# Two attention and feed-forward blocks on one core: weights split inside step 0, eight buffer pairs in the last stage

## What was changed

The 15 weight tiles are taken in the order of their first use. Two are split in step -2, behind the sums of the first layer norm; the other 13 are split one by one between the units of step 0, with their loads issued around it; the first state is set at the end of step 0. TensorE waits for two weights before step -1 and for all before step 1. The order tables are new: a few places of TensorE in A, and all five lists of B. In the last stage there are eight buffer pairs instead of four, made of tiles that pass B no longer needs; the bias is computed directly in the row layout of that stage, so its store and reload are gone; the reloads of hb are issued on the scalar engine's queue, those of x3 and the stores by the sync engine, each reload two places behind.

```diff
     "B": {
-        "PE": {0: "q0 x", 1: "p3.2 p3.3 x m1", 2: "x", 3: "y3 x k0", 4: "x", 5: "yT0 x", 6: "yT1",
...
+        "PE": {1: "x", 2: "p3.2 p3.3 x", 4: "x y3 q0 x k0 x x", 5: "yT0 x", 6: "yT1 p0.0 x m1", 7: "x",
...
+WEIGHTS = [W_DOWN_Q, W_KV, W_PROJ, W_F, U_F, W_I, U_I, W_G, U_G, W_O, U_O, W_BQ, W_BK, W_BV, W_BO]
+FIRST_WEIGHTS, RAW = 2, 6
+SPLIT_AT = {5 + 3 * (k - FIRST_WEIGHTS): k for k in range(FIRST_WEIGHTS, NW)}
+LOAD_AT = {8 + 3 * (k - RAW - FIRST_WEIGHTS): k for k in range(RAW + FIRST_WEIGHTS, NW)}
...
-XC = 4
+XC, C_LAG, H_LAG = 8, 2, 2
...
-        x_c = (x_in, x_res, xn, tok)
-        h_c = (x_new[:, :, :],) + tuple(gate[:, g, :, :].rearrange("p k (a c) -> p (k a) c", c=C) for g in range(3))
+        x_c = [a[:, 4 * i:4 * i + 4, :].bitcast(F32) for a in (ks, qs) for i in range(4)]
+        h_c = [probs[:, 2 * i:2 * i + 2, :].rearrange("p a (b c) -> p (a b) c", c=C) for i in range(4)] + \
+            [x_in[:, :, :], xn[:, :, :], h_in[:, :, :], v_next[:, :, :, :].rearrange("p b h d -> p b (h d)")]
...
             sp.dma_start(col[:, :], cols).then_inc(small_loaded, 16)
-            for i in range(NW):
-
-                if i >= 6:
-                    sp.wait_ge(w_low, i - 5)
-                sp.dma_start(gate[:, (i % 6) // 2, i % 2, :], wts[i]).then_inc(w_raw[i % 6], 16)
+
+            def load_weights(k):
+
+                if k >= RAW:
+                    sp.wait_ge(w_low, k - RAW + 1)
+                sp.dma_start(gate[:, k % RAW // 2, k % 2, :], wts[WEIGHTS[k]]).then_inc(w_raw[k % RAW], 16)
...
+                    if ph.shared and b0 == 0 and u in LOAD_AT:
+                        load_weights(LOAD_AT[u])
+                if ph.shared and b0 == -2:
+                    for k in range(FIRST_WEIGHTS):
+                        load_weights(k)
+                if ph.shared and b0 == -1:
+                    for k in range(FIRST_WEIGHTS, RAW + FIRST_WEIGHTS):
+                        load_weights(k)
...
             load_bo()
 
+            x3_c, out_c = rows(x3_dram), rows(out)
+            wait(sp, pass_b, "scores_full", NB - 1, UA)
+            wait(sp, pass_b, "x_stored", XC, 0)
+            wait(sp, pass_b, "ho_stored", XC, 0)
+            for i in range(XC):
+                sp.dma_start(x_c[i], x3_c[i]).then_inc(c_loaded[i], 16)
...
+            for i in range(4, XC):
+                sp.dma_start(h_c[i], h_rows[i]).then_inc(c_loaded[i], 16)
+            wait(sp, pass_b, "pv_done", NB - 1, GROUPS * NQ)
+            for i in range(4):
+                sp.dma_start(h_c[i], h_rows[i]).then_inc(c_loaded[i], 16)
...
-            wait_freed(sp, Bank("B", NB), None, *BIAS)
-            x3_c, h_rows, out_c = rows(x3_dram), rows(hb_dram), rows(out)
-            for i in range(XC):
-                sp.dma_start(x_c[i][:, :, :], x3_c[i]).then_inc(c_loaded[i], 16)
-                sp.dma_start(h_c[i], h_rows[i]).then_inc(c_loaded[i], 16)
-                if i == 0:
-                    sp.dma_start(tokens(bias_dram)[0], c_bias[:, :, :]).then_inc(bias_stored, 16)
-                    sp.wait_ge(bias_stored, 16)
-                    sp.dma_start(c_bias[:, :, :], rows(bias_dram)[0]).then_inc(bias_loaded, 16)
+            def next_x(t, i):
+                sp.wait_ge(out_stored[i], 16 * t + 16)
+                sp.dma_start(x_c[i], x3_c[XC * t + (XC + i)]).then_inc(c_loaded[i], 16)
 
             def store_c(t, last=False):
                 for i in range(XC):
                     sp.wait_ge(sum_c, XC * t + (i + 1))
-                    sp.dma_start(out_c[XC * t + i], x_c[i][:, :, :]).then_inc(out_stored[i], 16)
-                    if not last:
-                        sp.dma_start(h_c[i], h_rows[XC * t + (XC + i)]).then_inc(c_loaded[i], 16)
-                        sp.wait_ge(out_stored[i], 16 * t + 16)
-                        sp.dma_start(x_c[i][:, :, :], x3_c[XC * t + (XC + i)]).then_inc(c_loaded[i], 16)
+                    sp.dma_start(out_c[XC * t + i], x_c[i]).then_inc(out_stored[i], 16)
+                    if not last and i >= C_LAG:
+                        next_x(t, i - C_LAG)
...
+            def next_h(t, i):
+                act.wait_ge(sum_c, XC * t + (i + 1))
+                act.dma_start(h_c[i], h_rows[XC * t + (XC + i)]).then_inc(c_loaded[i], 16)
...
+                            if use == "lx2" and ph.shared and b0 == -2:
+                                for k in range(FIRST_WEIGHTS):
+                                    split_weights(k)
+                    if ph.shared and b0 == 0:
+                        if u in SPLIT_AT:
+                            split_weights(SPLIT_AT[u])
+                        if u == UA - 1:
+                            first_state(0)
+                            dve.wait_ge(S["c_low"], 1)
...
-            pe.wait_ge(w_low, NW)
...
+                    at = 2 * i + b
+                    blk = slice(at, T, TB) if by_rows else slice(at * P, at * P + P)
...
+                if ph.shared and b0 == -1:
+                    pe.wait_ge(w_low, FIRST_WEIGHTS)
+                if ph.shared and b0 == 1:
+                    pe.wait_ge(w_low, NW)
```

More of the change, by code:

```diff
@@ L111 @@
     "B": {
[16 rows of a table removed]
-               41: "hst"},
-    },
-}
[16 rows of a table added]
+    },
+}
+WEIGHTS = [W_DOWN_Q, W_KV, W_PROJ, W_F, U_F, W_I, U_I, W_G, U_G, W_O, U_O, W_BQ, W_BK, W_BV, W_BO]
+FIRST_WEIGHTS, RAW = 2, 6
+SPLIT_AT = {5 + 3 * (k - FIRST_WEIGHTS): k for k in range(FIRST_WEIGHTS, NW)}
+LOAD_AT = {8 + 3 * (k - RAW - FIRST_WEIGHTS): k for k in range(RAW + FIRST_WEIGHTS, NW)}
 BIAS = ["bias0", "bias1"]
 FULL_STEPS = (2, NB - 2)
-XC = 4
+XC, C_LAG, H_LAG = 8, 2, 2
 BANKED = ["xT0", "xT1", "lat", "q0", "kv", "k0", "q1", "k1", "v0", "v1", "m0", "m1", "m2", "m3", "y0", "y1", "y2", "y3",
@@ L248, in build @@
         hb_dram = nc.dram_tensor("hb_dram", (NB, T, C), F32, kind="Internal").ap()
-        bias_dram = nc.dram_tensor("bias_dram", (1, T, C), F32, kind="Internal").ap()
         scratch = nc.dram_tensor("scratch", (4, 3, D, 8, T), BF16, kind="Internal").ap()
@@ L314, in build @@
         c_start, bo_loaded = sem("c_start"), sem("bo_loaded")
-        bias_stored, bias_loaded = sem("bias_stored"), sem("bias_loaded")
         c_loaded = [sem(f"c_loaded{i}") for i in range(XC)]
@@ L320, in build @@
         v_heads = [v_sb[:, :, g, 0:4 * VW].rearrange("p b (h d) -> p b h d", d=VW) for g in range(GROUPS)]
-        x_c = (x_in, x_res, xn, tok)
-        h_c = (x_new[:, :, :],) + tuple(gate[:, g, :, :].rearrange("p k (a c) -> p (k a) c", c=C) for g in range(3))
+        x_c = [a[:, 4 * i:4 * i + 4, :].bitcast(F32) for a in (ks, qs) for i in range(4)]
+        h_c = [probs[:, 2 * i:2 * i + 2, :].rearrange("p a (b c) -> p (a b) c", c=C) for i in range(4)] + \
+            [x_in[:, :, :], xn[:, :, :], h_in[:, :, :], v_next[:, :, :, :].rearrange("p b h d -> p b (h d)")]
+        h_rows = rows(hb_dram)
         block = ctx.enter_context(nc.Block())
@@ L450, in _ @@
             load_bo()
+            x3_c, out_c = rows(x3_dram), rows(out)
[4 more added lines that the diff above has]
+                sp.dma_start(x_c[i], x3_c[i]).then_inc(c_loaded[i], 16)
+            wait(sp, pass_b, "ln_x", NB - 1, LN_OPS)
+            wait(sp, pass_b, "x2_stored", NB - 1, 16)
+            wait(sp, pass_b, "high_e", NB - 1, 2)
+            wait(sp, pass_b, "v_moved", NB - 1, GROUPS)
+            for i in range(4, XC):
[3 more added lines that the diff above has]
+                sp.dma_start(h_c[i], h_rows[i]).then_inc(c_loaded[i], 16)
             wait(sp, pass_b, "x_stored", NB - 1, 16)
             wait(sp, pass_b, "ho_stored", NB - 1, 16)
-            wait(sp, pass_b, "ln_x", NB - 1, LN_OPS)
-            wait(sp, pass_b, "ln_a", NB - 1, LN_OPS)
-            wait_freed(sp, Bank("B", NB), None, *BIAS)
-            x3_c, h_rows, out_c = rows(x3_dram), rows(hb_dram), rows(out)
-            for i in range(XC):
-                sp.dma_start(x_c[i][:, :, :], x3_c[i]).then_inc(c_loaded[i], 16)
-                sp.dma_start(h_c[i], h_rows[i]).then_inc(c_loaded[i], 16)
-                if i == 0:
-                    sp.dma_start(tokens(bias_dram)[0], c_bias[:, :, :]).then_inc(bias_stored, 16)
-                    sp.wait_ge(bias_stored, 16)
-                    sp.dma_start(c_bias[:, :, :], rows(bias_dram)[0]).then_inc(bias_loaded, 16)
+            def next_x(t, i):
+                sp.wait_ge(out_stored[i], 16 * t + 16)
+                sp.dma_start(x_c[i], x3_c[XC * t + (XC + i)]).then_inc(c_loaded[i], 16)
             def store_c(t, last=False):
@@ L468, in store_c @@
                     sp.wait_ge(sum_c, XC * t + (i + 1))
-                    sp.dma_start(out_c[XC * t + i], x_c[i][:, :, :]).then_inc(out_stored[i], 16)
-                    if not last:
-                        sp.dma_start(h_c[i], h_rows[XC * t + (XC + i)]).then_inc(c_loaded[i], 16)
-                        sp.wait_ge(out_stored[i], 16 * t + 16)
-                        sp.dma_start(x_c[i][:, :, :], x3_c[XC * t + (XC + i)]).then_inc(c_loaded[i], 16)
```

(48 more changed lines are left out.)

## What the kernel has to compute

```python
x = x + attn_a(layernorm(x))          # latent 128, one k/v head for 16 q heads, causal
x = x + ffn(layernorm(x))
x = x + attn_b(layernorm(x))          # 16 heads, causal
x = x + ffn(layernorm(x))

def ffn(x):                           # x: (T, B, I)
    def step(c, xt):
        ft = sigmoid(xt @ wf.T + c @ uf.T + bf)
        it = sigmoid(xt @ wi.T + c @ ui.T + bi)
        gt = tanh(xt @ wc.T + c @ uc.T + bc)
        return ft * c + it * gt, None
    c_final, _ = lax.scan(step, broadcast(in_c), x)
    return tanh(x @ wo.T + c_final @ uo.T + bo)
```

## Baseline

| what | value |
|---|---|
| median of 3 runs | 4441.65 us (4437.75 to 4444.85) |
| the profiled execution | 4442.3 us |
| its span in the profile | 4440.6 us |
| TensorE (PE) busy | 4104.4 us, 92% |
| VectorE (DVE) busy | 3427.9 us, 77% |
| ScalarE (ACT) busy | 2531.7 us, 57% |
| GpSimd (POOL) busy | 1769.6 us, 40% |
| HBM read, written | 286.53 MB, 178.26 MB |

### One profiled run, no edit

How to read it: one execution, slowest core, us unless ns; L and a number is a source line. 1 busy time by engine, 2 the same in 40 slices (tenths; PEclk the granted TensorE clock), 3 DMA queues, 4 the chain that set the end, 5 groups by cost and what they waited for, 6 DMA issues and landing times.

```text
span 4440.6 us, 112726 instructions
## 1 busy us (share of the span) xinstructions
PE 4104.4 (92%) x29072; PEld 2675.6 (60%) x29072; DVE 3427.9 (77%) x11788; ACT 2531.7 (57%) x5027; POOL 1769.6 (40%) x3727
## 2 busy tenths in 40 slices
PE   4999999999999999996899999999999999999920
PEld 2566666666666666665466666666666666666520
DVE  6888888888888888873787888887788788888522
ACT  2666666666566656652466666566566566656511
POOL 2333333333333333332444444444444444444224
PEclk8999999999999999998899999999999999999965
DMA  3222222222222222321544444444444444444258
GB/s 90 81 81 74 79 87 84 79 76 79 81 84 84 76 80 76 89 68 51 136 118 123 120 127 112 123 126 114 126 123 115 122 120 124 114 122 117 59 199 279
DMA packets 358523, 468.12 MB, mean 105 GB/s; under 512 B 54304, under 2 KB 307232, under 8 KB 358432
## 3 DMA queue, kind: packets, MB, share of 16 engines
q1 hardware_dynamic: 358432, 467.07, 36.2%
HBM read 286.53 MB, written 178.26 MB: 105 GB/s over the span
## 4 chain that ended last, share of the span: by engine, by line
PE 86%; issue 6%; ACT 2%; DVE 2%; POOL 2%; DMA 1%; SPq 0%; ACTq 0%; POOLq 0%; DVEq 0%
PE ps_w L934 40%; PE ps_y L1025 14%; PE ps_max L998 12%; PE ps_exp L1010 12%; PE ps_w L950 6%; ACT probs L655 1%; PE ps_w L1050 1%; DVE rest L808 0%; DVE ps_max L790 0%; ACT parts L616 0%; ACT y_raw L660 0%; POOL x_in L588 0%; POOL xn L588 0%; PE ps_w L983 0%; ACT xT_h L605 0%
## 5 line engine op out<-in xcount | busy, mean ns | idle before, releaser
L790 DVE CUSTOM_DVE_ANT_0 ps_max<-ps_max,neg_mask 128x512 f32<-128x512 f32 (+3 forms) x4096 | 1930.1, 513 | 521.4 <-PE ps_max L998 513.3
L514 POOL TENSOR_SCALAR_AFFINE_SELECT probs<-probs 128x128 f32<-128x128 f32 (+2 forms) x2816 | 1004.8, 364 | 2177.3 <-ACT probs L655 2153.8
L655 ACT ACTIVATE probs<-ps_exp 128x512 f32<-128x512 f32 (+1 forms) x2816 | 1457.7, 558 | 404.7 <-PE ps_exp L1010 293.1
L998 PE MATMUL ps_max<-ks,qs 96*128 96x512 bf16 (+3 forms) x4096 | 973.7, 305 | 38.3 <-DVE row_max L790 22.2
L1010 PE MATMUL ps_exp<-qs,ks 98*128 98x512 bf16 (+3 forms) x4096 | 941.9, 302 | 8.5 <-ACT probs L655 5.2
L1025 PE MATMUL ps_y<-probs,v_sb 128*32 128x512 f32 (+3 forms) x8192 | 701.7, 443 | 10.3 <-POOL probs L514 10.1
L998 PEld LDWEIGHTS ps_max<-ks,qs 96*128 96x128 bf16 x4096 | 348.3, 98 | 440.5 <-DVE row_max L790 199.3
L1010 PEld LDWEIGHTS ps_exp<-qs,ks 98*128 98x128 bf16 x4096 | 349.4, 98 | 383.1 <-ACT probs L655 143.5
L790 DVE DVE_READ_ACCUMULATOR2_ANT row_max<- 128x1 f32 x4096 | 578.5, 141 | 0.0
L667 ACT ACTIVATE gate<-ps_w,col 128x512 f32<-128x512 f32 x384 | 263.8, 687 | 549.7 <-PE ps_w L934 549.7
L1025 PEld LDWEIGHTS ps_y<-probs,v_sb 128*32 128x32 f32 x8192 | 195.0, 109 | 293.6 <-issue 172.6
(11 more groups left out here) (104 smaller groups left out, 6483.3 us busy)
## 6 DMA issues: line engine op xcount, KB each, us to landing
scratch<-parts SPq DMA_DIRECT2D x576, 128.0 KB
qs<-scratch SPq DMA_DIRECT2D x256, 192.0 KB, 3.0
qs<-scratch SPq DMA_DIRECT2D x256, 128.0 KB, 3.0
x_dram<-x_new SPq DMA_DIRECT2D x64, 512.0 KB, 3.7
ks<-scratch SPq DMA_DIRECT2D x128, 192.0 KB, 3.4
x_in<-x_dram SPq DMA_DIRECT2D x40, 512.0 KB, 4.7
x_res<-x_dram SPq DMA_DIRECT2D x40, 512.0 KB, 4.2
x_in<-x SPq DMA_DIRECT2D x32, 512.0 KB, 3.8
```

What stands on the lines that cost most here:

```text
L514: pool.affine_select(out=pr, in_=pr, compare_op=ALU.is_ge, fill=0.0, base=0, pattern=[[0, k], [1, P]], channel_multiplier=-1).then_inc(S[" ...
L655: act.activation(probs[:, P_AT[u], 0:used], ps_exp[:, E_AT[u], 0:used], ACT.Exp)\
L790: ins = dve.tensor_tensor_reduce(out=bank, in0=bank, in1=neg_mask[:, T - width:T], scale=1.0, scalar=LOWEST, op0=ALU.add, op1=ALU.max, acc ...
L998: ins = pe.matmul(bank, qs[0:ROWS, 4 * g + j, qb * P:(qb + 1) * P], ks[0:ROWS, 4 * g if ph.shared else 4 * g + j, 0:width], start=True, st ...
```

## Measured

Change in run time: -0.47%.

The changed kernel takes 4419.54 us (median; 4417.34 to 4425.10), the kernel before 4441.65 us: a ratio of 0.9953, 95% interval 0.9940 to 0.9966. That is 22 us faster, where 35 were forecast. The profiled execution spans 4417.8 us, before 4440.6.

What follows compares the result with a forecast made beforehand. The prediction took VectorE's weight splits and state to delay the start, TensorE to fill pass B and DMA queues to bound the last stage; -12, zero and -23 summed to -35 us: 4407 us, range 4388 to 4424.

Steps and rivals of the forecast that it cites:

- The start: Start of the kernel: first transposes near 17 us, 17 earlier, with 5 us given back in step 0; net -12 us.
- Pass B: Steady pass B: TensorE busy 996.6 us of 1000, so a new order has little to win; counted as zero.
- The danger named in the prediction: Pass B: if the new order makes TensorE wait 1.6 us in each of 32 steps, 51 us lost, time 4458 us.
- The last stage: After hb's last store: DMA queues bound; 158 us plus 3 for bias rows and 5 for the last chain, 166; net -23.
- the early loads are not hidden: Last stage: sync engine still issues the early loads behind hb's last store, so all 50.3 MB move after it.
- the ceiling: Last stage: full DMA share taken as 338 GB/s; eight pairs without bias round trip reach about 0.94, 318 GB/s, 158 us.

## Afterwards

### Why the prediction was right in direction and range, and wrong in its terms

The main cause of the measured 22 us is a last stage that became 52.4 us shorter, of which new order lists of pass B took back 37 to 39 us; an earlier start gave 7 to 8.

**The start, forecast at -12, was -7 to -8.** The first transposes did come 18 us earlier (15.94 us after, 34.03 before); the forecast had 17. What was under-counted is what the moved weight splits and the first state cost in step 0. The first store of pass A comes only 8.4 us earlier (139.06 us, before 147.47), so 9.7 us were given back where 5 were allowed. The waits of TensorE (who waited for whom: us in all, times, longest) name a part of the cause: in the changed kernel, from 40 to 140 us,

```profile
PE ps_max L1048 <- DVE row_max L833: 17.3, 24, 3.3
```

and in the kernel before, in the same part of the program, 58 to 150 us,

```profile
PE ps_max L998 <- DVE row_max L790: 9.8, 20, 2.0
```

With 13 splits and the first state between VectorE's row maxima, TensorE waits 7.5 us longer for the buffers that these free. Other waits became shorter: from the first transposes to the first store TensorE's idle time grew by 4.0 us only, and its busy time by 5.8 (88.62 us for the 463 matmuls, before 82.86), which no run explains. Two runs confirm the size of the net gain: the kernel with the new start and the new last stage took 4380.4 us, the one with the new last stage alone 4388.4.

**Pass B, forecast at zero, was +37: this step failed.** The prediction said that TensorE was busy 996.6 us of 1000 and that a new order had little to win. That bounds a gain and says nothing of a loss. With the lists of before put back and all else kept, the kernel took 4380.4 us instead of 4419.5, and all three stretches of pass B returned to their old length within 1.2 us. About half of the loss lies in the steady steps, 66.00 us each instead of 65.39. There the new lists place VectorE's subtraction for the state beside masks of GpSimd that TensorE needs soon after. A mask beside it takes 1.25 us instead of 0.29, and TensorE waits 0.70 us in every step; in the kernel before a mask beside the subtraction took 0.84 us, and TensorE did not wait. With the subtraction moved three units later the wait was 0.40 us, the step 65.7 and the kernel 9.8 us faster: so 0.27 of the 0.61 us are shown to come from its place, and the rest is not shown. The Trainium skill, "SBUF — State Buffer", section "Who interferes with whom", states that a VectorE instruction with two SBUF inputs contends with a GpSimd instruction that reads SBUF; this trace agrees, with 1.25 us against 0.29. The other half, 9.2 us while B fills and 9.9 while it drains, belongs to the lists too, as the run with the lists of before shows (111.3 us to fill, 231.4 to drain); which of their places costs it was not tried. The danger named in the prediction, a wait of 1.6 us in each step that turns the sum to a loss, was of the right kind and larger than what came.

**The last stage, forecast at -23, was -52.4: the term was mis-sized.** The mechanism held: the early loads are not hidden, as they are issued only behind the last store of hb (4280.67 behind 4277.65 us), and before the change the stage is bound by its transfers (the engines were not all idle, as was said: GpSimd worked 7.99 of 20 us in the window that was read, but that is far from full). Wrong was the ceiling. The prediction divided 294 GB/s by a DMA share (mean busy share of the 16 DMA engines) of 0.87 to get 338 GB/s at a full share, and took 0.94 of it. With eight pairs the share is 1.03 and the rate 407 to 419 GB/s in the windows from 4340 to 4380 us, so here the share of a stretch with few transfers in flight did not scale to the rate of a full one. With four pairs and one queue the stage took 176 us at 288 to 306 GB/s, with four pairs and two queues 167 us at 309 to 328, with eight pairs 140 us with one queue or two. The number of pairs (the depth) is therefore the largest part, 27 us with two queues and 36 with one. The second queue helped only while there were few pairs. That a wait for a store then holds up the loads behind it was the idea; it is not shown, as the sync engine waited for stores 22.6 us with one queue and 29.8 with two (4290 to 4410 us). The Trainium skill, "DMA: Bandwidth & Descriptors", section "Issuing engines are not separate DMA queues", says that transfers from all issuing engines run on the same 16 DMA engines and that several issuers save only issue time; with eight pairs this case agrees (4418.7 us with one queue, 4419.5 with two), with four pairs the second issuer was worth 9 us.

The errors, 29 us of gain too little in the last stage against 37 us of loss not counted in pass B and 4 to 5 us of gain too much at the start, nearly cancelled. It is by this luck that 4419.5 us lies within the range of 4388 to 4424.

### What to carry to other kernels

A busy share of nearly 100% on the limiting engine caps what a new order can win, not what it can lose: a change that brings several parts is to be priced part by part, and a part with no expected gain is worth a run without it. Here the kernel without the new lists of pass B is 39 us faster than the whole change. When transfers bind a stage, the rate at the share seen with a few buffers is not a ceiling; here twice the buffer pairs raised it from about 300 to about 400 GB/s, and which engine issued the loads then no longer mattered.

### What the runs showed of the hardware that was not expected

VectorE and GpSimd slow each other in the last stage. The bias addition on 128x1024 takes VectorE 1.23 us where GpSimd is idle (in the kernel before), and GpSimd's addition of the same size 2.33 to 2.34 us alone; where they overlap each takes about 3.3 us, near the sum of both. The timeline of the changed kernel (columns as above):

```profile
4315.17 3.32 POOL L615 TENSOR_TENSOR qs<-qs,x_in 128x1024 f32<-128x1024 f32 x1
4316.21 3.37 DVE L969 TENSOR_TENSOR h_in<-h_in,c_bias 128x1024 f32<-128x1024 f32 x1
4318.46 3.32 POOL L615 TENSOR_TENSOR qs<-qs,xn 128x1024 f32<-128x1024 f32 x1
4319.50 3.36 DVE L969 TENSOR_TENSOR v_next<-v_next,c_bias 128x1024 f32<-128x1024 f32 x1
```

At about 400 GB/s a sequence (1.57 MB) takes 3.9 us to move (an estimate from these two figures), so the two additions are no longer far from binding the stage themselves. For a while they do: with the reloads of hb on the sync engine's queue and eight pairs, both engines are busy for all 20 us from 4310 to 4330, at 351 GB/s.
